# Two fused channel-mixing layers on eight cores: where column tables are sent, how the opening loads are ordered, and when some stores are issued

### What is the reference?

```python
# x: (1, 16, 2048, 2048) f32; B = G = 1, I = 2, M = 16, T rows, S columns
def layer(x, w, qw1, qw2, kw1, kw2, qdd, kdd):
    ret = einsum('BGMTS,GMN->BGNTS', x, w + eye(16))
    hq  = einsum('BGMTS,BTGIM->BGITS', x, qw1)
    ret = ret + einsum('BGITS,BTGIM->BGMTS', hq, qw2)
    hk  = einsum('BGMTS,BSGIM->BGITS', x, kw1)
    ret = ret + einsum('BGITS,BSGIM->BGMTS', hk, kw2)
    return ret + x * qdd[by row] + x * kdd[by column]
out = layer(layer(x, L0 weights), L1 weights)
```

### What was edited?

Three things are changed. (1) The own stream's table for the step after next was sent at the end of the round of the second group of a step; it is now sent in the round of the fourth, and the swap stream's in that of the second group for the next step (it was the fourth, for the step after next). Both go out after the second of a round's four units and no longer after the last, and ScalarE spreads the swap stream's weights one round later. (2) In the opening phase VectorE builds the row tables of steps 0 and 1 (they were 0 and 3), GpSimd the others, and the first loads are ordered to match. (3) Of the 16 stores of a tile, six of the first and of the second tile and nine of the third are held back and issued in the next row phase, in reverse order, between the free loads; the last tile stores all at once.

```diff
--- before.py
+++ after.py
@@ -41,11 +41,13 @@
 RINGS = 2
 FIRSTS = RANK + 1
 DEPTHS = {"dve": 4, "pool": 3}
-TABLE_ROUND = {"own": 1, "swap": 3}
-SHARES = {0: ((0, 1, 2, 3),)}
+TABLE_ROUND = {"own": (3, 2), "swap": (1, 1)}
+TABLE_UNIT = 1
+SHARES = {1: ((0, 1, 2, 3),)}
 MAKES = {4: 1, 8: 2, 12: 3, 16: 4}
 EARLY_CHUNKS = 3
 WARMUPS = 28
+AT_ONCE = (CHUNKS, 7, 10)
 Q_LAG = 3
 K_LEAD = 2
 
@@ -158,7 +160,7 @@
         return step // LANES if layer == 0 else HALVES - 1 - step // LANES
 
     pieces = [(0, 0), (1, 0), (0, 1), (1, 1)]
-    by_vector = (0, 3)
+    by_vector = (0, 1)
     items = {
         "dve": [("piece", (0, 0))] + [("rows", (0, layer, r)) for r in by_vector for layer in range(LAYERS)],
         "pool": [("rows", (0, layer, r)) for r in range(STEPS) if r not in by_vector for layer in range(LAYERS)] + [
@@ -400,55 +402,63 @@
             load_factors(sp, "dve", 0)
             load_x(0, 0)
             load_x(0, 1)
+            load_factors(sp, "dve", 1)
+            load_x(0, 2)
             load_factors(sp, "pool", 0)
-            load_x(0, 2)
+            load_x(0, 3)
+            load_factors(sp, "dve", 2)
+            load_x(0, 4)
             load_factors(sp, "pool", 1)
-            load_x(0, 3)
-            load_factors(sp, "dve", 1)
-            load_x(0, 4)
+            load_x(0, 5)
+            load_factors(sp, "dve", 3)
+            load_x(0, 6)
             load_factors(sp, "pool", 2)
-            load_x(0, 5)
-            load_factors(sp, "dve", 2)
-            load_x(0, 6)
+            load_x(0, 7)
+            load_factors(sp, "dve", 4)
+            load_x(0, 8)
             load_factors(sp, "pool", 3)
-            load_x(0, 7)
-            load_x(0, 8)
+            load_x(0, 9)
+            load_x(0, 10)
             load_factors(sp, "pool", 4)
-            load_x(0, 9)
-            load_factors(sp, "dve", 3)
-            load_x(0, 10)
+            load_x(0, 11)
+            load_x(0, 12)
             load_factors(sp, "pool", 5)
-            load_x(0, 11)
-            load_factors(sp, "dve", 4)
-            load_x(0, 12)
-            load_factors(sp, "pool", 6)
             load_x(0, 13)
             load_x(0, 14)
             load_x(0, 15)
-            load_factors(sp, "pool", 7)
+            load_factors(sp, "pool", 6)
 
             def columns_order(tile):
                 return range(CHUNKS - 1, -1, -1) if tile % 2 else range(CHUNKS)
 
             free = CHUNKS - SHARED_PAIRS // CHUNK_PAIRS
             own_items = len(items["pool"]) - STEPS * LAYERS
+            late = []
             for tile in range(len(TILES)):
                 coming = list(columns_order(tile + 1))
                 if tile < LAST:
                     for n in range(free):
+                        for _ in range(2 if n == 0 else 1):
+                            if late:
+                                store(tile - 1, late.pop())
                         if tile == 0:
-                            load_factors(sp, "pool", 8 + n)
+                            load_factors(sp, "pool", 7 + n)
                         if tile == 1:
                             load_factors(sp, "pool", own_items + 3 + n)
                         if tile == 2 and own_items + 3 + free + n < len(items["pool"]):
                             load_factors(sp, "pool", own_items + 3 + free + n)
                         load_x(tile + 1, coming[n], coming[n - 1] if n else None)
                     if tile == 0:
-                        for i in range(8 + free, own_items + 3):
+                        for i in range(7 + free, own_items + 3):
                             load_factors(sp, "pool", i)
+                for c in late[::-1]:
+                    store(tile - 1, c)
                 leaving = [block_of(tile, "k1", n) // CHUNK_GROUPS for n in range(0, GROUPS, CHUNK_GROUPS)]
+                soon = AT_ONCE[min(LAST - tile, 2)]
+                late = leaving[soon:]
                 for n, c in enumerate(leaving):
-                    store(tile, c)
+                    if n < soon:
+                        store(tile, c)
                     if n >= 2 and tile < LAST and n - 2 < CHUNKS - free:
                         load_x(tile + 1, coming[free + n - 2])
             for c in range(CHUNKS):
@@ -583,8 +593,9 @@
                 asked = []
                 for tile, ph, n in some:
                     stream = stream_of(ph)
-                    if n % STEP_GROUPS == TABLE_ROUND[stream]:
-                        at = streams[stream].index((tile, ph, n // STEP_GROUPS)) + 2
+                    on, ahead = TABLE_ROUND[stream]
+                    if n % STEP_GROUPS == on:
+                        at = streams[stream].index((tile, ph, n // STEP_GROUPS)) + ahead
                         if at < len(streams[stream]) and streams[stream][at][1][0] == "k":
                             asked.append((stream, at))
                 return asked
@@ -625,7 +636,8 @@
                                 .rearrange("p n e -> p (n e)"), cols, start=True, stop=True)
                         if j == UNITS - 1:
                             last.then_inc(multiplied, 1)
-                send_tables(next_tables(some))
+                    if j == TABLE_UNIT:
+                        send_tables(next_tables(some))
 
 
 # ---- launch: every core has all the rows and its own eighth of the columns ----
```

### What did one profiled run look like?

One profiled execution on the slowest core, in us unless ns is written; L12 is line 12 of the kernel. 1 busy time (PEld: TensorE's weight loads), 2 busy tenths in 40 slices (PEclk: granted clock), 3 DMA queues, 4 the chain that ended last, 5 costly groups with the idle time before them and its releaser, 6 DMA issues.

```text
span 403.8 us, 18733 instructions; the slowest of 8 cores (396.7 to 403.8 us)
## 1 busy us (share of the span) xinstructions
PE 333.9 (83%) x8504; PEld 316.0 (78%) x8504; DVE 258.6 (64%) x349; ACT 238.9 (59%) x510; POOL 104.6 (26%) x133
## 2 busy tenths in 40 slices
PE   8895997779886888887857788898866879999994
PEld 8894997669776788777757687888765779989993
DVE  4364478773756688783646478785654678975663
ACT  1252567775655658776455467777663667986430
POOL 0667488740000075777100003810000000000000
PEclk9898899998999999999999989999998999999999
DMA  5999948660699875566699966634698972003998
GB/s 142 295 280 293 295 132 204 170 162 3 156 291 292 263 199 173 169 192 212 159 283 256 298 157 169 211 115 143 173 285 246 274 190 60 5 3 71 251 263 256
DMA packets 77806, 78.65 MB, mean 195 GB/s; under 512 B 8096, under 2 KB 73632, under 8 KB 77728
## 3 DMA queue, kind: packets, MB, share of 16 engines
q1 hardware_dynamic: 77728, 77.46, 68.3%
HBM read 43.89 MB, written 33.55 MB: 192 GB/s over the span
## 4 chain that ended last, share of the span: by engine, by line
PE 64%; issue 14%; DVE 8%; ACT 5%; DMA 4%; SPq 3%; POOL 1%; POOLq 0%
PE prod L622 58%; DVE ring_own L480 5%; ACT ring_swap L527 4%; PE prod L574 4%; DMA outer<-q_factors 3%; DMA pool_factors<-q_factors 2%; DVE outer L511 2%; PE own_table L574 2%; SPq L381 2%; ACT inner L540 1%; DVE inner L511 1%; SPq L348 0%; SPq L398 0%; SPq L357 0%; POOL pool_factors L320 0%
## 5 line engine op out<-in xcount | busy, mean ns | idle before, releaser
L622 PE MATMUL prod<-outer,ring_own 64*64 64x128 f32 x4096 | 275.0, 282 | 24.0 <-issue 18.9
L622 PE MATMUL prod<-inner,ring_swap 64*64 64x128 f32 x4096 | 270.5, 279 | 24.3 <-issue 13.8
L622 PEld LDWEIGHTS prod<-outer,ring_own 64*64 64x64 f32 x4096 | 258.5, 186 | 28.9 <-issue 23.2
L622 PEld LDWEIGHTS prod<-inner,ring_swap 64*64 64x64 f32 x4096 | 255.4, 185 | 32.3 <-issue 27.7
L511 DVE TENSOR_TENSOR outer<-prod,outer 128x512 f32<-128x512 f32 x128 | 88.2, 691 | 79.9 <-PE prod L622 78.9
L540 ACT ACTIVATE inner<-prod 128x512 f32<-128x512 f32 x128 | 75.1, 605 | 95.5 <-PE prod L622 95.5
L511 DVE TENSOR_TENSOR inner<-prod,inner 128x512 f32<-128x512 f32 x128 | 85.6, 687 | 32.7 <-PE prod L622 31.8
L540 ACT ACTIVATE outer<-prod 128x512 f32<-128x512 f32 x128 | 71.4, 595 | 42.3 <-PE prod L622 42.3
L527 ACT ACTIVATE ring_swap<-prod,same_e 128x256 f32<-128x256 f32 x128 | 50.0, 481 | 14.4 <-PE prod L574 14.4
L320 POOL TENSOR_TENSOR pool_factors<-pool_factors 128x512 f32<-128x512 f32 x31 | 33.5, 1079 | 94.7 <-DMA pool_factors<-q_factors 90.0
L527 ACT ACTIVATE ring_swap<-q_table,same_e 128x256 f32<-128x256 f32 x124 | 52.7, 500 | 0.0
(11 more groups left out here) (24 smaller groups left out, 27.0 us busy)
## 6 DMA issues: line engine op xcount, KB each, us to landing
outer<-x_tiles SPq DMA_DIRECT2D x64, 512.0 KB, 6.7
out_tiles<-outer SPq DMA_DIRECT2D x128, 256.0 KB, 4.6
pool_factors<-q_factors SPq DMA_DIRECT2D x28, 280.0 KB, 5.8
outer<-q_factors SPq DMA_DIRECT2D x4, 280.0 KB, 10.5
pool_factors<-k_factors SPq DMA_DIRECT2D x6, 140.0 KB, 5.5
outer<-k_factors SPq DMA_DIRECT2D x2, 140.0 KB, 4.2
base_sb<-base SPq DMA_DIRECT2D x2, 8.0 KB, 2.7
```

The source lines that it names most:

```text
L622: last = pe.matmul(prod[there * HALF:(there + 1) * HALF, bank(*group), j, :], ring[stream][rows, at % RINGS, :, :, one - first_matrix(tile ...
```

### How fast was the old version?

| | |
|---|---|
| median of 3 runs | 403.77 us (402.63 to 405.53) |
| the profiled execution's own time | 405.71 us |
| span of its slowest core | 403.8 us (cores 396.7 to 403.8) |
| TensorE matmuls busy | 333.9 us, 83% |
| VectorE busy | 258.6 us, 64% |
| ScalarE busy | 238.9 us, 59% |
| GpSimd busy | 104.6 us, 26% |
| HBM traffic | 192 GB/s mean; 43.89 MB read, 33.55 MB written |
| x loads | 64 of 512 KB, 6.7 us from issue to landing (median) |
| stores | 128 of 256 KB, 4.6 us |

### What did the forecast say?

Bounds were taken as loads in the opening, TensorE with evacuations in row phases, and a TensorE-ScalarE loop plus DMA queue order in shared column phases. Minus 3, 4, 3, 2, plus 4 made minus 8: 403.8 to about 396 us, range 386 to 407.

### What happened to the run time?

The edit cost 1.3% of the run time.

| | before | after |
|---|---|---|
| median | 403.55 us (402.63 to 405.53, 4 runs) | 410.31 us (410.05 to 410.9, 4 runs) |
| ratio to before | | 1.0133 [1.0089, 1.0177] |
| span of the profiled execution, slowest core | 403.8 us | 408.3 us |
| spans of the eight cores | 396.7 to 403.8 us | 401.2 to 408.3 us |

The change made the kernel slower: the medians lie 6.8 us apart, and the ratio puts it at 1.3%, between 0.9 and 1.8%. 396 us was forecast.

A forecast was written before the change was run, and what follows sets the result against it.

The forecast's parts named there:

- The nine stores moved into the last row phase cost nothing: Last row phase: nine stores moved there from their old place were put at no cost.
- Six late stores lengthen the chain in which each load waits for the one before: 0.5 us a link, plus 4 us over two phases: Two row phases: six 512 KB stores each, 6 us in all, about two thirds seen by TensorE: plus 4 us.
- Moving ScalarE's 1.56 us spread one round later only shifts its stall: ScalarE's spread of the swap weights: one round later only moves the stall, with no term in the sum.
- Sending the own table later removes its waits: minus 3 us in the opening: Opening phase, also fed by loads: later own table removes TensorE's waits for the table bank, about 3 us gained there.
- Minus 4 and minus 3 us for tables outside the opening: Outside the opening: 4 us from removed table waits; shared column phases: 3 us from table matmuls sent inside a round.
- minus 2 us for the last loads of the third tile: Last but one tile: the DMA queue reaches its last loads two stores earlier, gaining 2 us.
- the 12 that were counted: Whole kernel: gains of 3, 4, 3 and 2 us from tables and earlier last loads, before the stores' plus 4.
- The prediction's way to the slower side: Twelve links each grow 1.8 us, delaying column loads, and table gains vanish: about 413 us; slower given 0.16.

### Why was the prediction wrong: instructions behind the stores, and weights past their deadline?

**The main cause.** The change took 410.31 us against 403.55 (1.0133 times, interval 1.0089 to 1.0177), where 396 us was forecast. The larger part of the loss is the stores held back into the row phases (in which q0 and q1 share rounds). With only these put back to their old place the kernel ran at 0.995 times the time before, so they cost 1.8%, about 7 us. They do it mainly by delaying TensorE's own instructions. In a row phase TensorE uses up a 16 KB packet of instructions in about 4 us. Under queued-up stores the packets started 80 to 140 instructions later in the fourth row phase. With the stores late and ScalarE's spread as before, TensorE resumed 1.3 to 1.5 us after a packet's end, and steps of 4.1 us took 5.1 us, with stops of up to 1.2 us that name no releaser. When the nine stores of the third tile left one by one, that phase took 37.7 us, against 40.0 queued up and 37.4 with no store held back. The matmuls themselves were not slower: a mean of 272 ns in this phase, with the stores and in the kernel before. Of the 8.4 us that the stores cost in three row phases, 5.6 us stand right behind instruction packets; the rest is open. The Trainium skill, "Runtime: NRT & Kernel Launch", section "Instruction fetch mechanics", says that a sequencer fetches its program in 16 KiB blocks over a DMA queue of its own and that crossing a block is "mostly hidden". The packets of 16,384 bytes agree. The cost isn't hidden here: TensorE was held up behind packets for 4.5 us of the fourth row phase in the kernel before, and for 7.0 us with the same early spread and the stores queued up. The Trainium skill's "DMA: Bandwidth & Descriptors", section "Queues, rings and completion order", says that a DMA engine takes turns between queues by whole packets, which would make an instruction packet wait behind data; no run here shows the turns themselves.

**"The nine stores moved into the last row phase cost nothing."** This step failed, and with it the whole forecast of the stores. The fourth row phase had an idle DMA (5 GB/s in a slice of the page), and bytes put there were taken as free. They cost 2.6 us there (40.0 against 37.4 us).

**Six late stores lengthen the chain in which each load waits for the one before: 0.5 us a link, plus 4 us over two phases.** The sign was right, the mechanism and the size were not. The links did grow, from about 4 to 5.4 us, more than was forecast, and the first column store came 3.5 us later in the third tile. But the column phases after them were not longer (48.1 and 48.5 us against 48.3 and 49.8 with no store held back). The loss was already in the row phases: 2.3 and 3.5 us in the second and third. With the fourth it is 8.4 us, against a forecast of 4.

**"Moving ScalarE's 1.56 us spread one round later only shifts its stall."** This step failed too: it was put at nothing and was the second cause. Alone in the kernel before, this move cost 0.9% (1.0089, interval 1.0034 to 1.0144); put back in the row phases of the changed kernel it gave 0.8%, about 3 us. The swap weights of a step are first used three rounds after the round behind which they are now spread. With only this moved, ScalarE's spread ended at 349.60 us and TensorE resumed at 349.70, and it did so after seven spreads of the fourth row phase on every core: a stop of 0.61 us in a step, steps of 4.41 us instead of 4.1. In the row phases nothing was gained for it, since ScalarE reads its table from SBUF there and did not wait for it.

**Sending the own table later removes its waits: minus 3 us in the opening.** The waits went and the sign was right, but the reason was for the most part another. The 10.0 us of waits for the own table bank fell to 1.3, and the opening ended 4.2 us earlier. With the later table but the old loads, 5.3 us of the opening's 6.3 us of waits were still there, and the opening gained 1.7 us. The long wait stood behind a load of factors that landed at 34.01 us and that VectorE needed before its spread; the new load order and the choice of row tables removed it and gave 2.5 us. The prediction did not count them, so part of its near hit on the opening is luck. In the opening before, TensorE stood still for 5.0 us, until 38 us, and its granted clock read 0.50 (the 1.2 GHz level) from 37 to 43 us, against 1.00 (2.4 GHz) in the same stretch after. In these six us it did 46 matmuls before and 102 after. The stop cost more than its length.

**Minus 4 and minus 3 us for tables outside the opening, minus 2 us for the last loads of the third tile.** Over-sized. The three shared column phases (k1 of a tile beside k0 of the next) together gained 4.7 us, and 1.5 us of it is the held-back stores' doing (1.3 of it in the third, near the 2 us forecast). Table waits became waits for ScalarE: drained banks 13.9 us instead of 6.8, and 18.9 us of weight loads' idle time ended by swap weights. In the first of these phases the spreads of ScalarE stayed 5.7 to 6.2 us apart, against 6.06.

**The sum.** By phase: -4.2 in the opening, -4.7 in the shared column phases, +13.4 in the row phases, +0.3 in the last. That is about +5 us in the profiled runs. With both causes put back the kernel ran at 0.988 times the time before (interval 0.9764 to 0.9996). So the rest of the change is a gain of about 5 us by that ratio, rather than the 12 that were counted; the interval is wide, and only the gain in the opening is seen in that kernel's phases. What the prediction left out was larger. The prediction's way to the slower side, stores that delay the loads of the column phases and make it 413 us, lies near the measured time by luck: the column phases got no longer.

### What carries over to other kernels?

A phase whose DMA engines are idle is not a free place for transfers if an unrolled engine program runs at full rate there: its instructions come through the same engines. Look at the instruction queue of the profile, and at stops without a releaser that come once per packet of instructions; if they come, issue the transfers one at a time, which cost 0.3 us here. And before a spread, a copy or a table is moved by a round, count the rounds to its first use in every phase that runs the same code, not only in the one it is moved for.

### What did the runs show of the hardware that was not expected?

- TensorE resumed 1.34 to 1.52 us after the end of its own 16 KB instruction packet, four times in a row, and the packets of this kernel are 67 (1.10 MB). Idle times of TensorE that end 1.25 to 1.75 us after such a packet's end add up to 34 us per core in the kernel before (mean of eight cores), of 60 us of gaps over 20 ns between its matmuls; no other quarter of a microsecond, from 0 to 3 us after a packet, holds more than 2.4 us. So few of them are chance, and much of "issue" may be this. How much of the 34 us could be won back, no run tried.
- Nine stores of 512 KB cost a row phase 2.6 us when queued up, and eight or nine of them 0.3 us when each waited for the one before.
- Weights that ScalarE spread too late held TensorE up until 0.10 us after the spread's end, 56 times in 56 in one phase of eight cores, and the profile put this down to "issue".
- After a stop of 5.0 us TensorE's granted clock was 0.50 from 37 to 43 us: 56 matmuls took 5.53 us (39.04 to 44.57), and, back at 1.00, 232 took 12.72 us.
